# Half of u's channels convolved in PSUM by four tap-weighted projections, and the result stored from the gated branch's buffer

## The edit

The first half of u is convolved as before. For the second half, TensorE now does the whole convolution: four copies of the projection's weights, each multiplied by one tap of the convolution, are made once at the start (wu1, from a new input taps_u1), and four products over features shifted by 0 to 3 tokens are added up in PSUM. ScalarE then applies bias and SiLU straight from PSUM, ahead of the gate's SiLU and of the first half's. Apart from that, the final sum of GpSimd is written in place to g, the store reads g, and the tile res is gone. The diff, without the new semaphore's name in the lists:

```diff
         win = sb("win", [P, 2 * DI + 2 * NS])
+        wu1 = sb("wu1", [P, TAPS, P])
         wrep = sb("wrep", [P, P])
...
         g = sb("g", [P, NT, P])
-        res = sb("res", [P, NT, P])
...
         ident = row[:, R_ID, :]
-        first_loads = [(col[:], cols), (row[:, 0:R_SELB], rows[:, 0:R_SELB]), (win[:], w_in), (wrep[:], w_rep), (wq8[:], w_q)]
+        first_loads = [(col[:], cols), (row[:, 0:R_SELB], rows[:, 0:R_SELB]), (win[:], w_in), (wrep[:], w_rep), (wq8[:], w_q), (wu1[:], taps_u1)]
         later_loads = [(row[:, R_SELB:], rows[:, R_SELB:]), (wgu[:], w_gu), (wo[:], w_out), (wd[:], w_down)]
...
                         sp_.wait_ge(res_ready, 2 * k + b + 1)
-                        sp_.dma_start(tokens(out_t, k, CB * b, CB), res[:, CB * b:CB * b + CB]).then_inc(out_done, SEM_DMA)
+                        sp_.dma_start(tokens(out_t, k, CB * b, CB), g[:, CB * b:CB * b + CB]).then_inc(out_done, SEM_DMA)
...
                     pool.wait_ge(xf_in, SEM_DMA * (k + 1))
-                    reused(pool, out_done, SEM_DMA * BP * k)
                     for b in range(BP):
...
                         pool.wait_ge(sg_done, 2 * k + b + 1)
-                        TT(res[:, cc], g[:, cc], xf[:, cc], ALU.add).then_inc(res_ready, 1)
+                        TT(g[:, cc], g[:, cc], xf[:, cc], ALU.add).then_inc(res_ready, 1)
...
                     i_ = project_sequence(W, w, par, b)
+                i_.then_inc(sem, 1)
+
+            def project_taps(W, par, sem):
+                for b in range(BP):
+                    for i in range(TAPS):
+                        i_ = mm(W[:, SEQ * b:SEQ * b + SEQ], wu1[:, i, :], xrT[:, par, b, i:i + SEQ], start=(i == 0),
+                                stop=(i == TAPS - 1))
                 i_.then_inc(sem, 1)
...
-            pe.wait_ge(scaled_first, 2)
+            pe.wait_ge(scaled_first, 3)
             pe.wait_ge(act_set, 7)
...
                         project(W1, win[:, DI:DI + P], nxt, u_mm)
-                        project(W2, win[:, DI + P:2 * DI], nxt, u_mm)
+                        project_taps(W2, nxt, u1_mm)
                 if cur:
...
                     else:
-                        pe.wait_ge(u_conv, 6 * n + 3)
+                        pe.wait_ge(u_conv, 3 * n + 3)
                     spread(W1, row[:, R_SELB:R_SELB + 4, :], rep_mm)
...
                     pe.wait_ge(qf, n + 1)
-                    project(W2, win[:, DI + P:2 * DI], nxt, u_mm)
+                    project_taps(W2, nxt, u1_mm)
...
                     gate_up(k, W0, 0, 0)
-                    pe.wait_ge(u_conv, 6 * n + 3)
+                    pe.wait_ge(u_conv, 3 * n + 3)
                     gate_up(k, W1, 1, 0)
...
                     quantised_branch(k, par, 1)
-                    pe.wait_ge(u_conv, 6 * n + 6)
+                    pe.wait_ge(u_ready, 2 * n + 1)
                     gate_up(k, W2, 0, 1)
                 if not cur:
-                    pe.wait_ge(u_conv, 6 * n + 6)
+                    pe.wait_ge(u_ready, 2 * n + 1)
                     project(W2, win[:, 0:P], nxt, z_mm)
...
                 if b == 0:
-                    reused(act, res_ready, 2 * k)
+                    reused(act, out_done, SEM_DMA * BP * k)
                 for j in range(CB):
...
-            def last_tap(n, c_, par):
-                act.wait_ge(u_mm, 2 * n + c_ + 1)
-                A(u[:, par, c_, :], (W1, W2)[c_][:], ACT.Identity, bias=c(C_CB + c_),
-                  scale=c(C_CW + TAPS * c_ + TAPS - 1)).then_inc(u_tap, 1)
+            def last_tap(n, par):
+                act.wait_ge(u_mm, n + 1)
+                A(u[:, par, 0, :], W1[:], ACT.Identity, bias=c(C_CB), scale=c(C_CW + TAPS - 1)).then_inc(u_tap, 1)
...
                     if not cur:
-                        last_tap(n, 0, nxt)
+                        last_tap(n, nxt)
...
                     A(sr[:], sr[:], ACT.Arctan).then_inc(atan, 1)
-                    if not cur:
-                        last_tap(n, 1, nxt)
                     act.wait_ge(xqT_mm, n + 1)
...
                     reused(act, out_mm, 2 * k)
-                    last_tap(n, 0, nxt)
+                    last_tap(n, nxt)
                     for b in range(BP):
                         evacuate_hnT(k, W0[:, SEQ * b:SEQ * b + SEQ], b)
-                    last_tap(n, 1, nxt)
                     query_decays(n)
...
                 def silu_u(c_):
-                    act.wait_ge(u_conv, 6 * n + 3 * c_ + 3)
-                    A(u[:, nxt, c_, :], u[:, nxt, c_, :], ACT.Silu).then_inc(u_ready, 1)
+                    if c_:
+                        act.wait_ge(u1_mm, n + 1)
+                        A(u[:, nxt, 1, :], W2[:], ACT.Silu, bias=c(C_CB + 1)).then_inc(u_ready, 1)
+                    else:
+                        act.wait_ge(u_conv, 3 * n + 3)
+                        A(u[:, nxt, 0, :], u[:, nxt, 0, :], ACT.Silu).then_inc(u_ready, 1)
+                if has_n:
+                    silu_u(1)
                 if cur:
...
                     scale_quantised(k, par, 0)
-                if has_n:
-                    silu_u(1)
                 if cur:
...
-            def convolve(n, par, c_, W):
-                dve.wait_ge(u_tap, 2 * n + c_ + 1)
+            def convolve(n, par):
+                dve.wait_ge(u_tap, n + 1)
                 for i in range(TAPS - 1):
...
                     if i:
-                        dve.wait_ge(u_conv, 6 * n + 3 * c_ + i)
-                    uv = u[:, par, c_, :].rearrange("p (b t) -> p b t", b=BP)[:, :, sh:]
-                    V.scalar_tensor_tensor(uv, W[:].rearrange("p (b t) -> p b t", b=BP)[:, :, 0:SEQ - sh],
-                                           c(C_CW + TAPS * c_ + i), uv, ALU.mult, ALU.add).then_inc(u_conv, 1)
+                        dve.wait_ge(u_conv, 3 * n + i)
+                    uv = u[:, par, 0, :].rearrange("p (b t) -> p b t", b=BP)[:, :, sh:]
+                    V.scalar_tensor_tensor(uv, W1[:].rearrange("p (b t) -> p b t", b=BP)[:, :, 0:SEQ - sh],
+                                           c(C_CW + i), uv, ALU.mult, ALU.add).then_inc(u_conv, 1)
...
             rms_normalise(0, 0)
+            dve.wait_ge(scaled_first, 1)
+            V.tensor_tensor(wu1[:], wu1[:], win[:, DI + P:2 * DI].unsqueeze(1).broadcast_to([P, TAPS, P]),
+                            ALU.mult).then_inc(scaled_first, 1)
             V.tensor_scalar(wrep[:], wrep[:], c(C_N1), None, ALU.mult).then_inc(scaled_first, 1)
...
                 if has_n and not cur:
-                    convolve(n, nxt, 0, W1)
+                    convolve(n, nxt)
                 if has_n:
...
                     V.scalar_tensor_tensor(rk[:], th[:], -1.0, th[:], ALU.mult, ALU.max).then_inc(fabs, 1)
-                    convolve(n, nxt, 1, W2)
                 if cur:
...
                     rms_normalise_h(1)
-                    convolve(n, nxt, 0, W1)
-                    convolve(n, nxt, 1, W2)
+                    convolve(n, nxt)
                 if cur:
...
+    taps_u1 = np.ascontiguousarray(np.broadcast_to(cw[P:DI].T, (P, TAPS, P)))
     nc = bacc.Bacc("TRN2", target_bir_lowering=False, num_devices=1)
     arrays = {"x": v["a_x"], "w_in": w_in, "w_rep": w_rep, "w_gu": w_gu, "w_out": w_out, "w_down": w_down,
-              "w_q": w_q, "cols": cols, "rows": rows}
+              "w_q": w_q, "cols": cols, "rows": rows, "taps_u1": taps_u1}
     aps = [nc.dram_tensor(f"in_{k}", a.shape, mybir.dt.from_np(a.dtype), kind="ExternalInput").ap()
```

More of the change, by code:

```diff
@@ L58, in reused, with build @@
         engine.wait_ge(sem, n)
-def build(nc, x, w_in, w_rep, w_gu, w_out, w_down, w_q, cols, rows, out):
+def build(nc, x, w_in, w_rep, w_gu, w_out, w_down, w_q, cols, rows, taps_u1, out):
     x_t = x.rearrange("b (c p) d -> (b c) p d", p=P)
@@ L153, in build @@
             "stats mean_var rstd_t rstd r1_t r1 xn_ready amax xscale rxs xr_ready xs_t xq_ready")
-        (xrT_mm, xrT_ready, xqT_mm, xqT_ready, dt_mm, u_mm, bc_mm, ss_mm, z_mm, rep_mm, uT_mm,
+        (xrT_mm, xrT_ready, xqT_mm, xqT_ready, dt_mm, u_mm, u1_mm, bc_mm, ss_mm, z_mm, rep_mm, uT_mm,
          u_tap, u_conv, u_ready, bc_tap, bc_conv, bc_silu, bc_sq, ss_guard, ss_ln, bcn_ready,
          sz_ready, uT_ready) = sems(
-            "xrT_mm xrT_ready xqT_mm xqT_ready dt_mm u_mm bc_mm ss_mm z_mm rep_mm uT_mm "
+            "xrT_mm xrT_ready xqT_mm xqT_ready dt_mm u_mm u1_mm bc_mm ss_mm z_mm rep_mm uT_mm "
             "u_tap u_conv u_ready bc_tap bc_conv bc_silu bc_sq ss_guard ss_ln bcn_ready "
```

## What the kernel has to compute

```python
xn = layernorm(x)
# mixer: D_INNER = 256, 4 heads of 64, D_STATE = 16, D_CONV = 4
zxbcdt = rmsnorm(xn, norm1_w) @ in_proj_w.T
z, xBC, dt_raw = split(zxbcdt, [256, 544])
xp = pad(xBC, ((0, 0), (D_CONV - 1, 0), (0, 0)))
y = conv_b + sum(xp[:, k:k + l, :] * conv_w[:, k] for k in range(D_CONV))
u, Bm, Cm = split(silu(y), [256, 272])          # u: 256 channels
# Bm and Cm are normalised, dt = softplus(dt_raw + dt_bias), then a scan over tokens:
#   w = S * (w - dt*A*ys + dt*B*u); ys = ys + dt*w; o = ys . C,  S = 1 / (1 + dt^2 A)
h = xn + ((o + D * u) * silu(z)) @ out_proj_w.T
hn = rmsnorm(h, norm2_w)
s = h + (silu(hn @ gate_w.T) * (hn @ up_w.T)) @ down_w.T
g = silu(quantised_linear(xn) + bias)
out = x + s * g
```

## The kernel as it stood

| | before |
|---|---|
| median of 3 runs | 633.68 us (632.15 to 635.06) |
| the profiled execution's own time | 634.29 us |
| its span | 632.2 us |
| mean granted TensorE clock | 0.885 |
| TensorE matmuls, busy | 455.0 us (72%) |
| TensorE weight loads, busy | 307.3 us (49%) |
| VectorE, busy | 544.5 us (86%) |
| ScalarE, busy | 384.7 us (61%) |
| GpSimd, busy | 281.7 us (45%) |

### One profiled run, no edit

One profiled execution on the slowest core, in us unless ns is written; L12 is line 12 of the kernel. 1 busy time (PEld: TensorE's weight loads), 2 busy tenths in 40 slices (PEclk: granted clock), 3 DMA queues, 4 the chain that ended last, 5 costly groups with the idle time before them and its releaser, 6 DMA issues. The chain is left out here.

```text
span 632.2 us, 11946 instructions
## 1 busy us (share of the span) xinstructions
PE 455.0 (72%) x4784; PEld 307.3 (49%) x4784; DVE 544.5 (86%) x715; ACT 384.7 (61%) x616; POOL 281.7 (45%) x181
## 2 busy tenths in 40 slices
PE   1513757897588975797588974889657976789876
PEld 1211546464463654454473644546444645636644
DVE  6899999898989989899998989899898979975632
ACT  2747664947478382974649474874739656694152
POOL 4272453345714646246623558146452336335006
PEclk9957878998799977999779986999769997899989
DMA  6001000012001110012000120012000020000101
GB/s 192 1 23 43 3 1 1 1 35 68 1 2 31 38 35 0 2 35 69 2 1 0 34 68 1 1 33 59 11 0 2 0 68 2 1 1 18 52 1 33
DMA packets 26435, 15.31 MB, mean 24 GB/s; under 512 B 912, under 2 KB 25872, under 8 KB 26384
## 3 DMA queue, kind: packets, MB, share of 16 engines
q1 hardware_dynamic: 26384, 14.56, 8.0%
HBM read 10.37 MB, written 4.19 MB: 23 GB/s over the span
## 5 line engine op out<-in xcount | busy, mean ns | idle before, releaser
L397 PE MATMUL W<-gs,uT 128*64 128x128 f32 x512 | 56.6, 393 | 75.9 <-DVE gs L922 50.1
L432 PE MATMUL W<-hnT,wgu 128*128 128x512 f32 (+1 forms) x192 | 90.5, 608 | 17.8 <-DVE u L913 10.4
L397 PEld LDWEIGHTS W<-gs,uT 128*64 128x64 f32 x512 | 45.6, 205 | 82.7 <-issue 40.9
L302 POOL TENSOR_TENSOR ke<-ke,kf 128x1024 f32<-128x1024 f32 x8 | 20.9, 2607 | 114.0 <-ACT ke L702 99.5
L331 PE MATMUL W<-xrT,win 128*128 128x512 f32 x128 | 62.4, 612 | 6.3 <-DVE u L913 6.3
L913 DVE SCALAR_TENSOR_TENSOR u<-W,col,u 128x1018 f32<-128x1018 f32 (+2 forms) x48 | 60.8, 1278 | 7.1 <-ACT u L714 6.0
L432 PEld LDWEIGHTS W<-hnT,wgu 128*128 128x128 f32 (+1 forms) x192 | 32.2, 181 | 60.4 <-issue 26.5
L309 POOL TENSOR_TENSOR g<-g,row 128x1024 f32<-128x1024 f32 x8 | 18.8, 2351 | 78.3 <-ACT g L696 78.3
L284 POOL TENSOR_TENSOR lam<-lam,dt 128x1024 f32<-128x1024 f32 x8 | 26.7, 3335 | 56.7 <-ACT lam L754 53.6
L295 POOL TENSOR_TENSOR qc<-big 128x1024 f32<-128x1024 f32 (+3 forms) x32 | 50.9, 1617 | 0.0
L455 PE MATMUL W<-wd,ff 128*128 128x128 f32 (+1 forms) x384 | 44.5, 275 | 0.1
(11 more groups left out here) (147 smaller groups left out, 1233.8 us busy)
## 6 DMA issues: line engine op xcount, KB each, us to landing
xa<-in_x SPq DMA_DIRECT2D x8, 512.0 KB, 3.8
xf<-in_x SPq DMA_DIRECT2D x8, 512.0 KB, 4.5
out<-res SPq DMA_DIRECT2D x16, 256.0 KB, 2.4
row<-in_rows SPq DMA_DIRECT2D x1, 512.0 KB, 5.1
row<-in_rows SPq DMA_DIRECT2D x1, 384.0 KB, 4.4
wgu<-in_w_gu SPq DMA_DIRECT2D x1, 352.0 KB, 5.1
win<-in_w_in SPq DMA_DIRECT2D x1, 272.0 KB, 4.4
wd<-in_w_down SPq DMA_DIRECT2D x1, 192.0 KB, 5.3
```

The lines of the kernel that those rows point to most:

```text
L397: mm(W0[DH * e:DH * e + DH, SEQ * c_ + P * j:SEQ * c_ + P * j + P], uT[:, CB * b + j, DH * hh:DH * hh + DH], gs[:, hh, P * j:P * j + P], s ...
L432: return mm(W[0:w, SEQ * b:SEQ * b + SEQ], wgu[:, which, P * f:P * f + w], hnT[:, SEQ * b:SEQ * b + SEQ], start=True, stop=True)
```

## On the chip

New time over old: 1.0418, so slower.

| | before | after |
|---|---|---|
| median | 632.94 us (632.15 to 635.06, 4 runs) | 659.55 us (658.83 to 661.32, 4 runs) |
| ratio | | 1.0418 (95% interval 1.0382 to 1.0453) |
| span of the profiled execution | 632.2 us | 657.0 us |
| TensorE matmuls, busy | 455.0 us (72%) | 492.6 us (75%) |
| VectorE, busy | 544.5 us (86%) | 514.7 us (78%) |

The kernel is 26.6 us slower. VectorE works 29.8 us less, and none of it shows in the time.

A forecast was written before the change was run, and what follows sets the result against it. It took TensorE's longer projection, ahead of the transposes of normalised h and the ScalarE chain behind them, as what the feed-forward start waits for, not VectorE: 634 + 27 (seven pairs) + 4 (first pair) = 665 us, range 651 to 675.

The forecast's parts named there:

- The price of the products: TensorE, projection of u's second half: 4 instructions become 16 at 0.43 us, about 5.1 us per pair; transposes about 4.2 us later.
- How much of it gets through ScalarE: ScalarE chain from hnT to feed product: a 1.2 us copy leaves, a 1.06 us SiLU enters; shift stays about 3.9 us.
- Nothing is won back on VectorE: VectorE finishes taps 3.8 us earlier but waits for the gate, then works without a break to the down-projection add.
- The rival: VectorE's 3.8 us freed per pair bound each stage and added matmuls fit TensorE's idle time: about 603 us; chance faster 0.06.
- The first pair: Prepared alone: longer projection ahead of its norm product, z projection waiting for a late SiLU, three taps fewer; 4 us more.
- the seven stages: Steady stages that each prepare a pair: 7 x 3.9 = 27 us more.
- the shorter last stage: Last stage of the kernel: forecast to cost nothing.
- The store: Store from g's buffer: costs nothing, being done long before g is written again.

## Afterwards

### Why the prediction was right: the products stood ahead of the transposes

Forecast were 665 us and a range of 651 to 675; measured were 659.55 us against 632.94, a ratio of 1.0418 (1.0382 to 1.0453).

**The main cause.** Twelve more instructions of 0.43 us for each pair of sequences, the products for three more taps, stand in TensorE's list ahead of the transposes of the normalised h, and TensorE had only 0.85 us of idle time ahead of these transposes. This is shown from both sides. With one product for each sequence and everything else of the change kept, the kernel took 633.38 us, the time of the kernel before. With the projection of the second half made four times over and nothing else changed from the kernel before it took 661.88 us. With the same number of products put where TensorE waits for VectorE's masked scores it took 634.07 us. Neither the amount of TensorE work nor the rest of the change taken together costs anything by itself; the place does. One part of the rest matters once the transposes are late: with the gate's SiLU put ahead of both SiLUs of u, and the scaling of the quantised branch between those two, everything else as in the change, the kernel took 653.14 us, so some 6 of the 26.6 us hang on that order. The same order without the added products was not run.

In the Trainium skill, "PSUM — Partial Sum Buffer", section "Engine vs sequencer instructions", says that matmuls start and complete in program order. The trace agrees: hn was complete at 425.88 us, and its transposes started at 429.57, as the last product before them ended.

**The price of the products.** The prediction took 0.43 us for each of 12 added instructions, 5.1 us, from eight that took 3.65 us at the full clock. The 16 that now make up the projection of the second half took 7.03 us, the transposes were delayed by 4.14 us (forecast 4.2), and the granted clock in the stretch stayed 1.00. This step held.

**How much of it gets through ScalarE.** The prediction took one copy of about 1.2 us out of ScalarE's chain and put one SiLU of about 1.06 us in, and kept 3.9 us of the delay for each steady stage (4.2 - 1.2 + 1.06 is 4.06 us; nothing in it accounts for the other 0.16 us). It was 3.44 us on average over six stages, 3.27 us in the stage that it was read from. This term was sized too large. In the kernel before, ScalarE was busy with the copy of u and came to hnT 1.17 us after the transposes had begun; now it waits for them and copies hnT 0.63 us after they begin. So 0.54 us of the delay fell into time in which TensorE's result had waited for ScalarE. The rest of that step held: the query decay comes 2.53 us late, as the copy of the last tap that stood ahead of it is gone, and the gate's SiLU 3.54 us late, as the SiLU of u now stands ahead of that. With the order named above, the gate's SiLU first, a steady stage took 75.60 us instead of 76.69 us.

**Nothing is won back on VectorE.** The prediction read that VectorE, though 86% busy, would wait for the gate with the time that it saved. It did: VectorE idles 5.03 us ahead of the first feed product, where it had worked without a break, and 1.99 us ahead of the second. From there to the down-projection added to h it takes 10.60 us in both kernels. VectorE's busy time fell from 544.5 to 514.7 us. The rival, that VectorE's 3.8 us for each of eight pairs are what a stage waits for and that about 603 us were possible, is refuted by the kernel with one product for each sequence: VectorE worked 514.2 us and the time was 633.38 us. It waits there 2.08 us for the up projection and 1.56 us for the second gate. The taps of the second half had ended, in the kernel before, at 418.89 us, just ahead of the second gate product at 418.94; but TensorE's up products, which had waited 1.48 us for the taps of the first half, ended at 418.83 as well, and the quantised product behind ScalarE's scaling started at 418.67. Three paths ended there together, so shortening one alone gains nothing: with one product for each sequence the up products still end at 418.09 and the second gate product starts at 418.15, 9.87 us after VectorE's normalised h instead of 9.92 us. The prediction named the wait for the gate and not this tie.

In the Trainium skill, "Perfetto Trace Analysis", section "Identifying the Most-Contended Engine", says that the most-contended engine is the one with the highest occupancy (TensorE is judged by other measures) and that it is to be optimised first. By that, VectorE was the engine to relieve, at 86% of the whole and 12.88 of 13.90 us in this stretch; the traces here disagree for the work that was taken from it, as 30 us less left the time at 0.9991 of the kernel before.

**The first pair and the end.** Forecast were 4 us for the first pair. The first norm of h comes 2.21 us later than before: the product of the B and C norms waits behind the longer projection until 28.17 us (before 23.45), and VectorE gets back 3.9 us later on where its three taps are gone. The z projection does wait for a late SiLU there, 13.00 us (before 6.31 us, for a tap), as the page of the profile shows; but VectorE and ScalarE do most of their work on pair 0 in that time:

```profile
L330 PE MATMUL W<-xrT,win 128*128 128x512 f32 x96 | 48.6, 618 | 13.0 <-ACT u L830 13.0
```

How these add up to 2.21 us was read from the two traces and not tested. From the seventh of these norms, in the stage that prepares the last pair, to the end it is about 2.0 us, less than one stage's 3.4 us. That stage is longer by 3.38 us up to the first down-projection added to h (26.44 us after the norm, before 23.06), and what follows its second one, the final stage, is shorter by 1.43 us (48.77 instead of 50.20 us). Part of that ran at a granted clock of 0.80 before and of 1.00 now. The first fence is the windows view of before and, below the dots, the timeline's line of the output products that start in that window; the second is the same of after:

```profile
598.00:606.00 8.00, 5.66 (x41) 5.10 (x41) 4.55 (x8) 1.78 (x10) 0.00 (x0) 0.80 0.01 2
...
603.36 3.41 PE L415 MATMUL W<-wo,u 128*128 128x128 f32 x16 [2.28 <-DVE u L946]
```

```profile
624.20:632.20 8.00, 5.66 (x53) 4.97 (x52) 5.11 (x9) 1.91 (x11) 0.00 (x0) 1.00 0.00 1
...
629.54 2.05 PE L422 MATMUL W<-wo,u 128*128 128x128 f32 x16 [2.28 <-DVE u L953]
```

The change has no instruction there, and the same 16 output products take 3.41 us before and 2.05 us after: 1.36 of the 1.43 us lie in this one group. In the profiled executions of the five other kernels of the experiments the same products took 3.38 to 3.68 us at 0.81 to 0.86, two of these kernels with as many products as the change. So the 1.4 us go with the clock in that one execution and are no gain of the change as far as the traces show; they are luck, and why the clock differed there stays open. Together: 2.21 + 6 x 3.44 + 3.38 - 1.43 = 24.8 us, the difference of the spans (657.0 - 632.2). The forecast had 31 us; of the 6.2 us between, 3.0 are the seven stages (27 forecast, 24.0 measured), 1.8 the start (4 forecast, 2.2 measured) and 1.4 the shorter last stage. The medians are 26.6 us apart, 1.8 us more than the spans, as the profiled execution of the kernel before, at 634.29 us, lay above its median of 632.94 us and that of the changed kernel, at 658.83 us, below 659.55 us.

**The store.** It was forecast to cost nothing, and with the store from g alone the kernel took 632.63 us, a ratio of 0.9991 (0.9958 to 1.0023).

### What to carry to other kernels

An engine that is 86% busy doesn't have to be the bound of the stretch in which it is relieved: look at what the next wait on that engine will be once its work is gone, and which part of its work another engine waits for. Work moved to an engine with idle time pays its price, less the idle time right there, if it stands in that engine's list between a result and the operation that everybody waits for; here 5.1 us of products had 0.85 us of room in one place and 6.32 us in another. When an operation leaves one engine's list and another enters it, follow both lists separately: the delay through ScalarE shrank by one copy and grew again by one SiLU, and the order of the latter alone was worth about 6 us.

### What the runs showed of the hardware

TensorE's clock fell in the wait for the masked scores. In the one-product kernel the granted clock is 0.52 in the 4 us in which TensorE mostly idles ahead of the output products, and 0.63 in the next 4 us, in which it works without a break; with products in the wait it is 1.00 in both. Windows view of these two stretches, one-product kernel and then the kernel with the products in the wait (the seventh number is the clock, 0.50 being 1.2 GHz and 1.00 2.4 GHz):

```profile
386.00:390.00 4.00, 0.97 (x10) 0.97 (x12) 4.00 (x3) 1.79 (x2) 4.00 (x3) 0.52 0.00 0
390.00:394.00 4.00, 4.00 (x47) 3.08 (x44) 3.96 (x6) 0.60 (x1) 3.11 (x3) 0.63 0.00 0
```

```profile
386.00:390.00 4.00, 3.39 (x14) 1.36 (x14) 4.00 (x4) 1.97 (x2) 4.00 (x3) 1.00 0.00 0
390.00:394.00 4.00, 4.00 (x63) 3.40 (x58) 3.96 (x6) 0.60 (x1) 4.00 (x3) 1.00 0.01 4
```

The 16 instructions of the first output products take 1.09 us instead of 1.98 us. In the Trainium skill, "TensorE: Matmul & The Clock Gate", section "What's actually happening", says that the slow clock is the resting state and that activity lifts it; this pair of traces agrees. The kernel did not get faster by it: TensorE then waits for VectorE's state sums, 3.92 us instead of 2.12 us, and behind this longer wait the clock is lower (0.57 instead of 0.73 from 398 to 402 us), and the 12 matmul instructions of the state's products that follow take 2.84 us instead of 1.96 us.

ScalarE's switch of tables takes 1.28 us in all: the load starts at 432.25 us, 0.02 us after the query decay has ended, and the next SiLU at 433.54 us. In the Trainium skill, "ScalarE: Activation LUTs", section "What ACT_TABLE_LOAD costs", gives about 1,283 ns for the load, as here, and about 1,380 ns of drain beside it; no such time shows in this trace, and here the measurement decides.
